# Segment maxima of attention scores in two linked steps on 64 partitions, and column blocks of the edge-count matrix turned by TensorE

### Which function is being tuned?

```python
def _ga_layer(h, src, dst, Wq, Wk, Wv, Wo, g, b):     # H = 8 heads, DK = 32; run twice in _L2_gnn_ref
    ...
    e = jnp.sum(q[dst] * k[src], axis=-1) / np.sqrt(DK)
    m = jax.ops.segment_max(e, dst, num_segments=n)
    a = jnp.exp(e - m[dst])
    z = jax.ops.segment_sum(a, dst, num_segments=n)
    alpha = a / (z[dst] + 1e-09)
    msg = v[src] * alpha[:, :, None]
    agg = jax.ops.segment_sum(msg, dst, num_segments=n).reshape(n, H * DV)
    return _layer_norm(agg @ Wo + h, g, b)
...
def _L3_gnn_ref(verts, edges, w0_w, w0_b, w1_w, w1_b):
    verts_w0 = verts @ w0_w.T + w0_b
    verts_w1 = verts @ w1_w.T + w1_b
    src = jnp.concatenate([edges[:, 1], edges[:, 0]])
    dst = jnp.concatenate([edges[:, 0], edges[:, 1]])
    neighbor_sums = jax.ops.segment_sum(verts_w1[src], dst, num_segments=verts.shape[0])
    return verts_w0 + jnp.pad(neighbor_sums, ((0, 0), (0, pad)))
...
x = _layernorm(x + _L0_gnn_ref(x, edge_index, 3125, L0_gnn_W, L0_gnn_b), axis=-1)
x = _layernorm(x + _L1_gnn_ref(x, edge_index, ...), axis=-1)
x = _layernorm(x + _L2_gnn_ref(x, src, dst, ...), axis=-1)
x = _layernorm(x + _L3_gnn_ref(x, edge_index_t, ...), axis=-1)
```

### What was edited?

Attention: scores of a batch are turned once, to 64 rows (8 pairs x 8 heads) of 128 edges. For each row VectorE takes the maximum over the edges of the first node and over those of the last one (with masks built once in `build_tables` and loaded per batch). The two values of each row are laid out and brought by a matmul to 8 rows of 16 values, where two short scans link them through the batch; another matmul takes the linked values back to the 64 rows, and two scans of 128 elements, started from them, give the segment maxima. The work is placed at j = 2, 3, 4 and 5 of the batch two before. Neighbour sums: the column block is loaded untransposed, ScalarE widens it to float32, TensorE turns it in 25 blocks of 128 x 128 through one PSUM bank, in seven pieces, between the matmuls of the row block before; VectorE adds each piece.

```diff
...
             sp.dma_start(t.x[:, :].rearrange("p (b f) -> p b f", b=NB),
                          d.x.rearrange("(b p) f -> p b f", p=P)).then_inc(xloaded, 16)
-            sp.wait_ge(bias_copied, CH)
+            sp.wait_ge(masks_ready, CH)
             for c in range(CH):
                 n = min(P, K - c * P)
-                sp.dma_start(d.bias[c * P * P:(c * P + n) * P].rearrange("(k e) -> k e", e=P),
-                             bias_rows[0:n, c, :]).then_inc(stored, 16)
+                sp.dma_start(d.masks[c * P:c * P + n, :, :], masks[0:n, c, :].unsqueeze(1).to_broadcast([n, H, ROW])
+                             ).then_inc(stored, 16)
+                sp.dma_start(d.links[c * P * 2:(c * P + n) * 2].rearrange("(k e) -> k e", e=2),
+                             links[0:n, c, :]).then_inc(stored, 16)
             sp.wait_ge(xloaded, 16)
-            sp.wait_ge(stored, CH * 16)
+            sp.wait_ge(stored, 2 * CH * 16)
...
                 dve.wait_ge(bias_done, c + 1)
                 dve.tensor_scalar(bias_rows[0:m, c, :], t.ps[5 + c % 2][0:m, 0:P], -BIG, None,
                                   ALU.mult).then_inc(bias_copied, 1)
+                dve.wait_ge(bias_copied, c + 1)
+                fresh, to_first, to_last = masks[0:m, c, 0:P + 1], masks[0:m, c, P + 1:2 * P + 1], masks[0:m, c, 2 * P + 1:ROW]
+                dve.memset(masks[0:m, c, 0:1], 0.0)
+                dve.memset(masks[0:m, c, P:P + 1], 0.0)
+                done(dve.tensor_copy(masks[0:m, c, 1:P], bias_rows[0:m, c, 1:P]))
+                dve.tensor_tensor_scan(to_last[:, ::-1], fresh[:, 1:P + 1][:, ::-1], fresh[:, 1:P + 1][:, ::-1], 0.0,
+                                       ALU.min, ALU.min)
+                done(dve.tensor_tensor_scan(to_first, fresh[:, 0:P], fresh[:, 0:P], 0.0, ALU.min, ALU.min))
+                dve.tensor_copy(links[0:m, c, 0:1], bias_rows[0:m, c, 0:1])
+                done(dve.tensor_copy(links[0:m, c, 1:2], to_first[:, P - 1:P]))
+                dve.sem_inc(masks_ready, 1)
...
         product = t.s1
         scores = sb("scores", [P, 2, G * H])
         below = sb("below", [P, 2, G * H])
-        fresh = sb("fresh", [H, 2, G * P + 1])
-        run_max = sb("run_max", [H, 2, G * P])
-        seg_max = t.work[0:H, :, :].rearrange("p a b -> p (a b)")
+        GH = G * H
+        masks = sb("masks", [GH, 2, ROW])
+        links = sb("links", [H, 2, 2 * G + 1])
+        own_pair = sb("own_pair", [GH, G])
+        own_head = sb("own_head", [GH, H])
+        head_own = sb("head_own", [H, G, H])
+        ends = sb("ends", [GH, 2])
+        laid_out = sb("laid_out", [GH, G, 2])
+        chain_max = sb("chain_max", [H, 2, 2 * G])
+        full_max = sb("full_max", [H, 2 * G])
+        picked = sb("picked", [GH, G, 2])
+        limits = sb("limits", [GH, 2])
+        from_left = sb("from_left", [GH, P])
+        seg_max = t.work[0:GH, 0, 0:P]
+        unused = t.work[0:GH, 0, P:2 * P]
+        unused_2 = t.work[0:GH, 0, 2 * P:3 * P]
         first_max = sb("first_max", [1, H])
         drop = sb("drop", [1, H])
         shrink = sb("shrink", [1, H])
...
         turned_bank = t.ps[0]
-        score_bank = t.ps[5]
+        score_rows = t.ps[5][0:GH, 0:P]
+        end_rows = t.ps[5][0:H, P:P + 2 * G]
+        limit_rows = t.ps[5][0:GH, P + 2 * G:P + 4 * G]
         weight = t.ps[6][:, 0:G * H]
...
             def step(i, slot):
                 if in_loop(i) or i >= 2:
                     sp.wait_ge(seg_max_ready, i - 1)
-                sp.dma_start(fresh[:, slot % 2, 0:G * P],
-                             d.bias[bass.ds(i * G * P, G * P)].partition_broadcast(H)
+                sp.dma_start(masks[:, slot % 2, :], d.masks[bass.ds(i * G, G), :, :].rearrange("k h n -> (k h) n")
+                             ).then_inc(fresh_loaded[slot % 2], 16)
+                sp.dma_start(links[:, slot % 2, 0:2 * G], d.links[bass.ds(i * 2 * G, 2 * G)].partition_broadcast(H)
                              ).then_inc(fresh_loaded[slot % 2], 16)
...
                 pe.matmul(t.ps[1 + j // 2 % 2][:, j % 2 * D:(j % 2 + 1) * D], onehot_t[:, j // HG, j % HG, :], t.q[:, bass.ds(bin_ * D, D)],
                           start=True, stop=True).then_inc(query_done, 1)
-            def turn_scores(b, par, half):
-                pe.wait_ge(score_ready, b * (G // 2) + (half + 1) * (HG // 2))
-                if in_loop(b) or 2 * b + half >= 1:
-                    pe.wait_ge(run_max_ready, 2 * b + half)
-                for j in range(HG):
-                    col = (half * HG + j) * H
-                    mm = pe.transpose(score_bank[0:H, j * P:(j + 1) * P], scores[:, par, col:col + H], t.ident[:, :])
-                mm.then_inc(score_turned, 1)
+            def turn_scores(b, par):
+                pe.wait_ge(score_ready, (b + 1) * (G // 2))
+                if in_loop(b) or b >= 1:
+                    pe.wait_ge(seg_max_ready, b)
+                pe.sem_inc(waited, 1)
+                pe.transpose(score_rows, scores[:, par, :], t.ident[:, :]).then_inc(score_turned, 1)
+            def turn_ends(b):
+                pe.wait_ge(laid_out_ready, b + 1)
+                pe.sem_inc(waited, 1)
+                pe.matmul(end_rows, own_head[:, :], laid_out[:, :, :].rearrange("p j t -> p (j t)"),
+                          start=True, stop=True).then_inc(ends_turned, 1)
+            def turn_limits(b):
+                pe.wait_ge(full_ready, b + 1)
+                pe.matmul(limit_rows, head_own[:, :, :].rearrange("p j h -> p (j h)"), full_max[:, :],
+                          start=True, stop=True).then_inc(limits_turned, 1)
             def turn_max(b, par):
                 pe.wait_ge(seg_max_ready, b + 1)
                 if in_loop(b) or b >= 2:
                     pe.wait_ge(rescaled, b - 1)
                 pe.sem_inc(waited, 1)
-                for j in range(G):
-                    mm = pe.transpose(max_cols[:, j * H:(j + 1) * H], seg_max[:, j * P:(j + 1) * P],
-                                      t.ident[0:H, 0:H])
+                mm = pe.transpose(max_cols, seg_max, t.ident[0:GH, 0:GH])
                 if in_loop(b) or b >= 1:
-                    mm = pe.transpose(old_max, run_max[:, 1 - par, G * P - 1:G * P], t.ident[0:H, 0:H])
+                    mm = pe.transpose(old_max, chain_max[:, 1 - par, 2 * G - 1:2 * G], t.ident[0:H, 0:H])
                 mm.then_inc(max_turned, 1)
...
                     if has_pair(s - QUERY):
                         query(i - 1, s - QUERY, j)
                     if j == 2 and has_batch(i - 2):
-                        turn_scores(i - 2, slot % 2, 1)
-                    if j == HG + 2 and has_batch(i - 1):
-                        turn_scores(i - 1, 1 - slot % 2, 0)
+                        turn_scores(i - 2, slot % 2)
+                    if j == 3 and has_batch(i - 2):
+                        turn_ends(i - 2)
                     if j == 4 and has_batch(i - 2):
+                        turn_limits(i - 2)
+                    if j == 5 and has_batch(i - 2):
                         turn_max(i - 2, slot % 2)
                     if j == 7 and has_batch(i - 2) and (in_loop(i) or i >= 3):
                         spread_shrink(i - 2, (slot - 2) % SLOTS)
...
         @block.vector
         def _(dve):
             for par in range(2):
-                dve.memset(fresh[:, par, G * P:G * P + 1], 0.0)
+                dve.memset(links[:, par, 2 * G:2 * G + 1], 0.0)
+            blocks = t.ident[0:GH, 0:GH].rearrange("p (j h) -> p j h", j=G)
+            dve.tensor_reduce(own_pair[:, :], blocks, AX_X, ALU.add)
+            dve.tensor_reduce(own_head[:, :], blocks.rearrange("p j h -> p h j"), AX_X, ALU.add)
+            dve.tensor_copy(head_own[:, :, :], t.ident[0:H, 0:H].unsqueeze(1).to_broadcast([H, G, H])
+                            ).then_inc(helpers_ready, 1)
+            dve.wait_ge(helpers_ready, 1)
...
                                   product[:, :, :].rearrange("p a (h e) -> p (a h) e", h=H), AX_X, ALU.add
                                   ).then_inc(score_ready, 1)
-            half = G * P // 2
-            def first_scan(b, par):
-                dve.wait_ge(fresh_loaded[par], (b - par) * 8 + 16)
-                dve.wait_ge(score_turned, 2 * b + 1)
+            def own(rows):
+                return own_pair[:, :].unsqueeze(2).to_broadcast([GH, G, 2])
+            def find_ends(b, par):
+                dve.wait_ge(fresh_loaded[par], (b - par) * 16 + 32)
+                dve.wait_ge(score_turned, b + 1)
+                dve.sem_inc(ends_waited, 1)
+                first, last = masks[:, par, P + 1:2 * P + 1], masks[:, par, 2 * P + 1:ROW]
+                dve.tensor_tensor_reduce(unused, score_rows, first, 1.0, -BIG, ALU.add, ALU.max, ends[:, 0:1]
+                                         ).then_inc(ends_found, 1)
+                dve.tensor_tensor_reduce(unused_2, score_rows, last, 1.0, -BIG, ALU.add, ALU.max, ends[:, 1:2]
+                                         ).then_inc(ends_found, 1)
```

(152 more changed lines are left out.)

### Where does the old version spend its time?

The page is one execution under the profiler, slowest core; times in us unless marked ns, Lnnn a source line. Parts: engine busy times, 40 slices in busy tenths (PEclk is TensorE's granted clock), DMA queues, the critical chain, the costliest instruction groups (busy, mean ns, idle before and its releaser), DMA issues. The chain is left out here.

```text
span 4216.3 us, 77285 instructions
## 1 busy us (share of the span) xinstructions
PE 3373.9 (80%) x15062; PEld 2137.3 (51%) x15063; DVE 3101.6 (74%) x6431; ACT 1710.1 (41%) x4220; POOL 1859.1 (44%) x1890
## 2 busy tenths in 40 slices
PE   3999998688888972887888878688888878769797
PEld 2555554344444451755555555465555545449744
DVE  4777776776666637299999999739999999862366
ACT  0677776366666632333333332133333333223201
POOL 1777775377666500255555553025555555300000
PEclk8999999899999996899889898698888898869999
DMA  1444444244444401355444443044444444300294
GB/s 50 154 152 155 158 157 141 72 154 150 143 143 143 138 26 39 113 140 136 128 134 132 126 137 89 18 130 135 132 129 131 131 132 129 87 25 18 58 286 106
DMA packets 244750, 501.57 MB, mean 119 GB/s; under 512 B 113793, under 2 KB 140630, under 8 KB 244502
## 3 DMA queue, kind: packets, MB, share of 16 engines
q0 software_dynamic: 106496, 330.67, 28.8%
q1 hardware_dynamic: 134496, 165.40, 11.6%
q10 hardware_dynamic: 3510, 3.20, 0.2%
HBM read 368.55 MB, written 110.11 MB: 114 GB/s over the span
## 5 line engine op out<-in xcount | busy, mean ns | idle before, releaser
L1322 POOL DMA_INDIRECT rows<-dram_kv,index x832 | 913.4, 1098 | 319.1 <-issue 234.4
L627 PE MATMUL bank<-src_onehot_a,dst_onehot_a 128*128 128x512 fp8e4 (+1 forms) x3640 | 840.8, 362 | 0.0
L1381 PE MATMUL bank<-rows,edge_node 128*128 128x264 f32 x1664 | 631.9, 467 | 129.0 <-DVE acc L1548 128.2
L639 PE MATMUL bank<-rows,onehot_a 128*128 128x257 f32 (+1 forms) x1664 | 542.6, 408 | 153.6 <-DVE acc L733 127.4
L733 DVE TENSOR_TENSOR acc<-bank,acc 128x257 f32 (+1 forms) x832 | 352.7, 424 | 424.5 <-PE bank L639 384.4
L1345 PE MATMUL bank<-queries,node_edge 128*128 x1664 | 613.1, 456 | 48.5 <-DVE s L1466 12.2
L603 POOL DMA_INDIRECT rows<-in_x,index x416 | 450.6, 1083 | 159.4 <-issue 116.2
L627 PEld LDWEIGHTS bank<-src_onehot_a,dst_onehot_a 128*128 128x128 bf16 x3640 | 348.2, 99 | 339.5 <-issue 21.2
L603 POOL DMA_INDIRECT rows<-dram_x,index x416 | 432.3, 1039 | 159.2 <-issue 116.5
L639 PEld LDWEIGHTS bank<-rows,onehot_a 128*128 128x128 f32 x1664 | 289.6, 193 | 342.7 <-DVE acc L733 242.6
L1345 PEld LDWEIGHTS bank<-queries,node_edge 128*128 128x128 f32 x1664 | 315.7, 218 | 242.9 <-issue 218.4
(11 more groups left out here) (254 smaller groups left out, 4591.2 us busy)
## 6 DMA issues: line engine op xcount, KB each, us to landing
dram_edge_counts<-row_counts SPq DMA_DIRECT2D x104, 800.0 KB
rows<-dram_edge_counts SPq DMA_DIRECT2D x25, 800.0 KB, 4.7
rows<-dram_kv,index POOLq DMA_INDIRECT x832
dram_kv<-kv_out SPq DMA_DIRECT2D x50, 260.0 KB, 2.0
rows<-in_x,index POOLq DMA_INDIRECT x416
rows<-dram_x,index POOLq DMA_INDIRECT x416
dram_x<-x SPq DMA_DIRECT2D x50, 128.0 KB, 1.7
fresh<-dram_segment_bias SPq DMA_DIRECT2D x104, 32.0 KB
```

The costliest lines, as they stand in the source:

```text
L627: mm = pe.matmul(counts(c), dst_onehot[:, ring, n, :], src_onehot[:, ring, n, :].bitcast(F8)[:, edges(c)], start=c in ON_DVE and n == 0, s ...
L639: pe.matmul(part, onehot[:, j // HG, j % HG, :], t.rows[:, slot, j, 0:cols], start=True, stop=True, skip_group_check=True).then_inc(part_d ...
L1322: pool.indirect_dma_start(t.rows[:, slot, j, :], None, d.kv, bass.IndirectOffsetOnAxis(t.index[:, slot, j:j + 1], 0)).then_inc(gathered[sl ...
L1381: pe.matmul(t.ps[3 + j % 2][:, 0:W], onehot[:, slot, j, :], t.rows[:, slot, j, 0:W], start=True, stop=True).then_inc(part_done, 1)
```

### How long did it take before?

| | |
|---|---|
| time, median of 3 runs | 4216.96 us (4216.78 to 4218.89) |
| the profiled execution, own time | 4218.31 us |
| its span | 4216.3 us |
| busy over the span: PE, DVE, ACT, POOL | 80%, 74%, 41%, 44% |
| 3000 to 3200 us (second attention): PE, DVE, ACT, POOL busy | 162.78, 187.63, 67.02, 109.75 us |
| same stretch: granted TensorE clock, DMA rate | 0.88, 130 GB/s |
| 4060 to 4140 us (neighbour sums): PE, DVE busy | 77.39, 48.27 us |
| same stretch: granted clock, DMA rate | 1.00, 278 GB/s |

### Did it help?

Slower: a run takes 3.0% more time than it did.

The kernel after takes 4345.7 us (median of 4 runs, 4343.99 to 4348.76), against 4217.89 us before: a ratio of 1.0304 (95% interval 1.0286 to 1.0322). It is 128 us slower.

| stage | before, us | after, us | difference |
|---|---|---|---|
| preparation (`build_tables`) | 77.2 | 82.7 | +5.5 |
| first aggregation (code not touched) | 638.4 | 689.0 | +50.6 |
| second aggregation (code not touched) | 688.9 | 689.8 | +0.9 |
| attention, layer 1 | 876.7 | 864.9 | -11.8 |
| attention, layer 2 | 878.3 | 847.2 | -31.1 |

What follows compares the result with a forecast made beforehand. VectorE was taken to bound attention and TensorE the neighbour sums. From 4217 us, 160 gained in attention, 105 lost in neighbour sums and 7 in preparation gave about 4169 us, range 4090 to 4245.

Steps and rivals of the forecast that it cites:

- 105 us were forecast: Neighbour sums: the stage loses about 105 us, because TensorE, already its limit, gets 25 turns per row block.
- 94 for the turns: Neighbour sums: 25 turns of 128x128 on TensorE, four in 0.60 us, cost 3.75 us per row block, 94 us in all.
- handing pieces through one bank: Neighbour sums: passing the turned pieces through one PSUM bank adds perhaps 10 us.
- 1.55 us gained per batch of attention: Attention: VectorE's saved work less new waits gains 1.55 us in each of 104 batches, about 160 us.
- 1.95 us less work for VectorE: Attention: three scans of 4.80 us per batch give way to 2.85 us of new work, gaps included.
- 0.4 us of new waits: Attention: four TensorE round trips per batch replace two, and adds queue behind turning, costing 0.4 us per batch.
- 0.50 and 0.27: Attention: new VectorE scans take 0.50 us twice (128 elements) and 0.27 us twice (16 elements) per batch.
- The four handoffs to TensorE per batch: Attention: four round trips replace two; each has a place's work to hide behind, with 0.4 us of new waits taken.
- The preparation's 7 us: Preparation: the mask table costs some 7 us more of VectorE's chain.
- The strongest way to slower: Attention handoffs stall VectorE over 1 us per batch and one bank serializes neighbour sums: about 4260 us; slower had chance 0.23.
- The way through the single bank: Neighbour sums: the single PSUM bank serializes turning and adding; with the handoff stalls, about 4260 us; slower had chance 0.23.

### Why was the prediction wrong?

The forecast was 4169 us, 4090 to 4245, probably faster; it came out at 4345.7.

**The main cause of the slower kernel** is the neighbour stage: it grew from 156.8 to 269.8 us, 113 of the 126 us between the two profiled spans. With the old neighbour stage put back alone the kernel took 4238.8 us, 107 less than the 4345.7 with the new one. TensorE was the limit of that stage already (77.39 of 80 us busy) and was given 625 turns of 128 x 128. This step was right in cause and sum: 105 us were forecast, of them 94 for the turns and 10 for handing pieces through one bank. That the sum came so close is partly luck, since its two terms were off in opposite directions. Four turns hold TensorE for 0.47 us, not 0.60, which makes 73 us for all of them; and the handing on costs 0.18 us in each full piece of 1.51, about 30 us by that estimate. With VectorE's addition cut to half the columns a full piece took 1.29 us and the stage 251.8. Waits of 13.4 us for ScalarE's widening were not in the sum.

**The step that failed first: 1.55 us gained per batch of attention.** Forecast were 1.95 us less work for VectorE and 0.4 us of new waits, 160 us in all. The work was sized well: the new operations take about 2.5 us where the scans took 4.80, and the new scans 0.47 us for 64 rows of 128 elements and 0.18 to 0.23 for 8 rows of 16, where 0.50 and 0.27 had been worked out from the length of a row alone. But the stages gained 43 us. The waits were looked for at the wrong place. The four handoffs to TensorE per batch were feared, and they are hidden: the only wait for one of them that VectorE shows is 1.3 us in the 52 batches of the second attention. What was not in the sum is VectorE's own register load, 0.67 us of the sequencer's time in each of the eight places (steps) of a batch, unchanged by the edit. Before, it was done while earlier work ran, at one place a scan of 2.28 us, and 0.5 us in all stood idle ahead of the score reduction. At two places it now follows operations of 0.17 and 0.48 us and stands bare, and VectorE idles 119.7 us ahead of the score reduction in the two layers, 1.15 per batch, nearly all of it "issue" in the profile. With the same load moved behind the 0.69 us reduction the kernel took 4261.5 us, 84 less, and 5 us of that idle time were left. In that run the second attention is 81.4 us shorter than before the change, 1.57 us per batch where 1.55 were forecast. The Trainium skill (DMA: Bandwidth & Descriptors, Latency and other measured facts) gives a floor of about 600 ns for a `tensor_load`. The trace does not agree: the load's own record lasts 0.30 us, and 0.67 are the load with the arithmetic and the check around it.

**The step that was missing: a stage that the diff does not touch.** The first aggregation went from 638.4 to 689.0 us, since the mask table puts 32 more instructions into VectorE's stream ahead of its loop. The loop has 351 instructions between closing branches. In the kernel before it runs 300 us without a fetch on the instruction queue of 8 KB packets; in the kernel after 29 packets come in 300 us, and VectorE stands 2.7 to 3.2 us behind the branch of each round, where it had stood 0.23. The kernel before with 32 memsets that do nothing, at the same place, has the same 689.3 us; the kernel after with 100 of them has 641.6 us again, and 4267.4 in all. The ten stalls sum to some 27 us more than before. The rest of the 51 us goes with TensorE's granted clock. TensorE stands idle for about 3.1 us in a stall, and behind it the clock is 0.50 (1.2 GHz) for 3.4 or 6.8 us in turn, where it had been 1.00 throughout; from the lengths of the two kinds of rounds, 52.2 and 53.7 us, these stretches cost some 23 us, an estimate. From 300 to 600 us the clock is 1.00 again with the 100 memsets. The Trainium skill (Runtime: NRT & Kernel Launch, Instruction fetch mechanics) says that a taken branch whose target is outside a window of two blocks of 16 KiB has to wait for a fetch. The trace agrees on the wait, 2.7 to 3.2 us with a packet fetched in each; its packets are of 8 KB.

The same effect cost the first attention about 25 us: in each of 11 rounds it has a second stall of some 2.2 us behind the branch, which the second attention and the kernel with 100 memsets have not (864.9 against 837.8 us with them).

The account closes, if the two losses in attention add up, which no single run shows: 43 us gained, with the 84 that the moved load gave back and the 27 that the 100 memsets gave back there, make 154 of the 160 forecast. The preparation's 7 us were 5.5. And 4169 us, with 117 us of attention gain that did not come, 51 us of the first aggregation and 8 us more in the neighbour stage, is 4345, or 4344 with the shorter preparation.

The strongest way to slower that was named, linked handoffs that stall VectorE by over 1 us per batch, had the size of the loss (1.15 us of idle time per batch) and the wrong cause. The way through the single bank, named with it, was real: about 30 of the 113 us that the neighbour stage lost.

### What carries over to other kernels?

When a long operation is replaced by short ones, list what the engine's sequencer does beside them: a register load that was hidden behind 2.28 us shows up behind 0.17 us, and issuing it behind the longest operation of the place gave back 84 us. A loop's time can depend on where it lies in the instruction stream: before crediting or blaming an edit, compare the stages that it does not touch, and look at the instruction queue in the loop and at idle time marked "issue". Work moved from the DMA queues to the engine that limits the stage is paid in full.

### What was not expected of the hardware?

- In the first aggregation's loop of 351 VectorE instructions, five packets of 8 KB came in each round when it stalled: two just behind the branch and others about 90, 223 and 347 instructions behind it. With 32 instructions fewer ahead of it, or 100 more, the packets came only in the loop's first pass, about 131 and 256, or 122 and 252, instructions from its start, and no later round fetched. By these places the loop touched four such blocks when it stalled and three when it did not.
- The identical code of one stage took 638.4 or 689.3 us, 8% apart, with nothing else changed than 32 memsets ahead of it.
- A stall of 2.7 to 3.2 us on VectorE cost a round of that loop 4.7 to 6.2 us, since TensorE, left idle in it, went on at a granted clock of 0.50 for 3.4 or 6.8 us.
